# A fused scan and expert kernel: expert numbers and first rows loaded into registers one by one, not in groups per turn

## The edit

The group load at `r == 0` is gone on SyncE, TensorE and VectorE. Each tile's value is loaded by a load of its own, at the place in the step where it is used: on TensorE one ahead of the gate and up products and one ahead of the down product, on VectorE one ahead of the tile's places and weights, on SyncE one ahead of the load of the tile's rows. On TensorE that makes 16 values in a turn instead of 11, on VectorE 8 instead of 11, on SyncE 8 as before.

```diff
--- before.py
+++ after.py
@@ -1201,11 +1201,14 @@
 
             return not isinstance(i, int) or (0 <= i - lag < NTILE)
 
-        def load_many(engine, row, most):
-
-            return nc.values_load_multi_w_load_instructions(
+        def load_one(engine, row, most):
+
+            return nc.values_load(
                 row, engines=[engine], min_val=0, max_val=most,
-                skip_runtime_bounds_check_because="the table is worked out from counts and its tiles end at the last")[1]
+                skip_runtime_bounds_check_because="the table is worked out from counts and its tiles end at the last")
+
+        def expert_of(engine, tile):
+            return load_one(engine, tab_row[0:1, 0, bass.ds(LAG + tile, 1)], E - 1)
 
         NC = 2
         x1_d, rows_d = after.x1_d, after.rows_d
@@ -1232,19 +1235,16 @@
             for par in range(2):
                 sp.wait_ge(after.scattered[par], 16 * TS * TOPK * (NCH - 2) // 2 + 16)
 
-            first_rows = []
-
             def step(i, r):
 
-                if r == 0:
-                    first_rows[:] = load_many(mybir.EngineType.SP, tab_row[0:1, 1, bass.ds(LAG + i, 8)], E * CAP - P)
                 if valid(i, 0):
+                    first_row = load_one(mybir.EngineType.SP, tab_row[0:1, 1, bass.ds(LAG + i, 1)], E * CAP - P)
 
                     wait(sp, tx_full, i - XR + 1)
 
                     sp.sem_inc(after.seen, 1)
                     wait(sp, places_done, i - XR + 1)
-                    sp.dma_start(xg[:, r % XR, :], rows_d[bass.ds(first_rows[r], P), :]).then_inc(xg_landed[r % XR], 16)
+                    sp.dma_start(xg[:, r % XR, :], rows_d[bass.ds(first_row, P), :]).then_inc(xg_landed[r % XR], 16)
                 if isinstance(i, int) and i < NCH:
                     load_x(sp, i)
 
@@ -1322,11 +1322,7 @@
             pe.wait_ge(s_w, 16 * (E // 4))
             pe.wait_ge(tab_back, 1)
 
-            experts_of = []
-
             def step(i, r):
-                if r == 0:
-                    experts_of[:] = load_many(mybir.EngineType.PE, tab_row[0:1, 0, bass.ds(i, 8 + LAG)], E - 1)
                 if valid(i, 0):
 
                     pe.wait_ge(xg_landed[r % XR], 16 * (i // XR + 1) if isinstance(i, int) else (i - r % XR) * 4 + 16)
@@ -1337,7 +1333,7 @@
                 if valid(i, 1):
 
                     q = (r + 1) % 2
-                    e = experts_of[r + LAG - 1]
+                    e = expert_of(mybir.EngineType.PE, i - 1)
                     pe.wait_ge(xgT_done, i)
                     wait(pe, thm_done, i - 2)
                     for k in range(KD):
@@ -1355,7 +1351,7 @@
                 if valid(i, 3):
 
                     q = (r + 1) % 2
-                    e = experts_of[r + LAG - 3]
+                    e = expert_of(mybir.EngineType.PE, i - 3)
                     pe.wait_ge(hT_done, i - 2)
                     wait(pe, y_done, i - 4)
                     pe.matmul(td_ps[:, q, :], hT[:, q, :], wd[:, bass.ds(e, 1), :], start=True, stop=True).then_inc(td_full, 1)
@@ -1580,14 +1576,10 @@
             ve.tensor_copy(C, px[:, 1, 0:E]).then_inc(after.px_free[1], 1)
             ve.memset(half, -0.5)
             ve.wait_ge(tab_back, 1)
-            of_tile = []
-
             def step(i, r):
-                if r == 0:
-                    of_tile[:] = load_many(mybir.EngineType.DVE, tab_row[0:1, 0, bass.ds(i, 8 + LAG)], E - 1)
                 if valid(i, 1):
 
-                    slot, x_slot, e = (r - 1) % YR, (r - 1) % XR, of_tile[r + LAG - 1]
+                    slot, x_slot, e = (r - 1) % YR, (r - 1) % XR, expert_of(mybir.EngineType.DVE, i - 1)
                     ve.wait_ge(xg_landed[x_slot], 16 * ((i - 1) // XR + 1) if isinstance(i, int)
                                else (i - 1 - x_slot) * 4 + 16)
                     ve.sem_inc(after.seen, 1)
```

## The computation

```python
h = softmax(x @ router_weight.T)                     # (4096, 32)
_, top_idx = top_k(h + e_score_bias, 6)
top_w = take(h, top_idx); top_w /= clip(top_w.sum(-1))
gate, up = split(einsum('th,eih->tei', x, gate_up_proj))
y = einsum('tei,ehi->teh', silu(gate) * up, down_proj)
out = einsum('teh,te->th', y, combine(top_idx, top_w)) + shared_out
x = layernorm(x + out)
```

## The kernel as it stood

| | |
|---|---|
| median of 3 runs | 1781.07 us (1780.36 to 1781.36) |
| profiled execution | 1782.37 us, span 1780.5 us |
| TensorE matmul busy | 1259.6 us, 71% |
| VectorE busy | 1450.3 us, 81% |
| ScalarE busy | 864.4 us, 49% |
| GpSimd busy | 1162.1 us, 65% |
| TensorE busy from 1380 to 1480 us | 92.83 us of 100, at a granted clock of 1.00 |
| VectorE busy in the same stretch | 57.63 us of 100 |

### Its profile

The page is one execution under the profiler, slowest core; times in us unless marked ns, Lnnn a source line. Parts: engine busy times, 40 slices in busy tenths (PEclk is TensorE's granted clock), DMA queues, the critical chain, the costliest instruction groups (busy, mean ns, idle before and its releaser), DMA issues. The chain is left out here.

```text
span 1780.5 us, 25379 instructions
## 1 busy us (share of the span) xinstructions
PE 1259.6 (71%) x5848; PEld 898.3 (50%) x5911; DVE 1450.3 (81%) x2776; ACT 864.4 (49%) x1722; POOL 1162.1 (65%) x790
## 2 busy tenths in 40 slices
PE   6557566667648567666765856645899999999894
PEld 2334344435425434443443544544677777777552
DVE  3899999999999999999999998983555555555576
ACT  4656556566655555655655554422333333333222
POOL 1646656669749848956965985856666555555786
PEclk9777788679689689777977957666999999999997
DMA  8012012103102302301310321518665555555665
GB/s 280 31 36 83 1 31 66 36 32 123 66 24 99 99 1 87 123 11 54 120 47 15 118 76 68 214 38 296 199 192 179 166 166 164 164 163 161 253 224 198
DMA packets 103881, 200.53 MB, mean 113 GB/s; under 512 B 16497, under 2 KB 63729, under 8 KB 102769
## 3 DMA queue, kind: packets, MB, share of 16 engines
q1 hardware_dynamic: 82768, 133.42, 24.2%
q0 software_dynamic: 21024, 66.09, 10.0%
HBM read 124.74 MB, written 74.71 MB: 112 GB/s over the span
## 5 line engine op out<-in xcount | busy, mean ns | idle before, releaser
L924 POOL TENSOR_TENSOR dbu<-dtu,bb 128x1024 f32<-128x1024 f32 x256 | 603.9, 2359 | 305.4 <-DVE hc L1012 300.9
L1003 DVE TENSOR_TENSOR_SCAN h<-da_ps,carry,dbu 128x512 f32<-128x512 f32 x512 | 627.1, 1265 | 32.5 <-ACT da_ps L848 24.9
L848 ACT ACTIVATE da_ps<-early_room,a_neg 128x512 f32<-128x512 f32 x512 | 348.8, 681 | 333.5 <-DVE h L1003 331.4
L751 PE MATMUL y_ps<-identity,hc 128*128 128x128 f32 x2048 | 344.8, 325 | 122.4 <-DVE hc L1012 121.5
L751 PEld LDWEIGHTS y_ps<-identity,hc 128*128 128x128 f32 x2048 | 309.7, 171 | 40.1 <-issue 25.5
L1451 POOL DMA_INDIRECT results<-g,place x224 | 215.3, 961 | 170.7 <-issue 103.4
L728 PE MATMUL px<-early_room 128*128 128x512 f32 x576 | 304.9, 659 | 14.1 <-issue 7.0
L1012 DVE TENSOR_TENSOR hc<-h,cb_ps 128x1024 f32<-128x1024 f32 x256 | 307.6, 1202 | 6.3 <-PE cb_ps L740 2.6
L740 PE MATMUL cb_ps<-bc,sel 128*128 128x512 bf16 x194 | 90.1, 464 | 296.4 <-DVE hc L1012 296.4
L740 PEld LDWEIGHTS cb_ps<-bc,sel 128*128 128x128 bf16 x256 | 26.4, 103 | 517.3 <-DVE hc L1012 502.0
L1344 PE MATMUL ps<-early_room,gT 128*128 x896 | 233.1, 383 | 0.9 <-DVE gT L1604 0.8
(11 more groups left out here) (191 smaller groups left out, 1531.8 us busy)
## 6 DMA issues: line engine op xcount, KB each, us to landing
xg<-expert_rows SPq DMA_DIRECT2D x224, 160.0 KB
bb<-b_rows SPq DMA_DIRECT2D x128, 256.0 KB, 3.3
early_room<-results SPq DMA_DIRECT2D x32, 768.0 KB, 4.6
early_room<-guT_d SPq DMA_DIRECT2D x8, 1024.0 KB, 14.3
expert_rows<-pads POOLq DMA_DIRECT2D x2, 2560.0 KB, 10.5
early_room<-xT_d SPq DMA_DIRECT2D x8, 512.0 KB, 3.8
xr<-x_d SPq DMA_DIRECT2D x8, 512.0 KB, 5.2
x_rows<-x SPq DMA_DIRECT2D x8, 512.0 KB, 4.2
```

What stands on the lines that cost most here:

```text
L751: mm = pe.matmul(y_ps[:, t, m * P:(m + 1) * P], hc[:, s % 2, m, t * P:(t + 1) * P], ident[:], is_transpose=True, start=(s % NST == 0 and m ...
L848: act.activation(da_ps[:, m, :], dt[par][:, mt, :], ACT.Exp, scale=a_neg[:, mt, n:n + 1]).then_inc(da_full, 1)
L924: pool.tensor_tensor(dbu[:, s % 2], dtu[:, MH * half:MH * (half + 1), :], bb[:, n, :].unsqueeze(1).to_broadcast([P, MH, CH]), ALU.mult).th ...
L1003: ve.tensor_tensor_scan(h[:, s % HR, m, :], da_ps[:, m, :], dbu[:, s % 2, m, :], carry[:, n, m0 + m:m0 + m + 1], ALU.mult, ALU.add).then_i ...
```

## A guess before measuring

TensorE was taken to bound the expert-tile loop; some 23 of 26 turns, saving 0.9 to 1.2 us each, made 21 to 28 us, hence 1759 us predicted, range 1749 to 1796 us.

## Measured

Run time went up by 0.7%.

The changed kernel took 1795.16 us (median of 4 runs, 1793.37 to 1795.79) against 1781.21 us for the kernel before beside it: a ratio of 1.007, with a 95% interval of 1.0057 to 1.0083. That is 14 us slower. The profiled execution took 1795.79 us, its span is 1794.0 us.

The account below looks back on a forecast made before the run.

Parts of the forecast that it names:

- The array bounds the loop: In the loop over expert tiles, TensorE bounds the kernel; its only listed wait is 1.04 us a turn at the transposes.
- That pause disappears: At the turn of eight tiles, the branch and one load are left, which should be hidden for the most part.
- A single load is at most 0.2 us: On TensorE's sequencer, in every tile: two loads, an estimated 0.4 us in 1.62 us, hidden by its 0.8 us lead.
- 21 to 28 us gained: Over the loop's 26 turns, some 23 are bound by the wait; each gains 0.9 to 1.2 us.
- The other side: On TensorE's sequencer, 0.8 us a load makes 1.8 us a tile against 1.62; about 1794 us; slower had chance 0.31.
- The loads on SyncE and VectorE lie off the path: VectorE pauses 1.8 us a turn but has idle time; its pause ends where TensorE's first product is due.

## Looking back

### Why the prediction was wrong

The prediction was that the changed kernel would be faster, 1759 us; it is 14 us slower than the kernel before. The main cause is that TensorE's sequencer (the part of the engine that loads registers, works on them, waits, branches and issues the matmuls) ran out of time: with two single loads for every tile it had 14.86 us of work for a turn of eight tiles, for which the array, which does the matmuls, needs 13.0. In 200 us of the loop a single gap between the sequencer's records (loads, register operations, semaphores, branches) was over 0.2 us, against 100 in the kernel before. With the loads put back into one group on TensorE alone, and single loads kept on VectorE and SyncE, the kernel took 1780.92 us against 1782.07 for the kernel before, so the whole loss lies on TensorE. With a third load for every tile it took 1880.43 us, 0.41 us for each load added to the loop; with the down product using the register that the gate and up product had loaded, where one turn holds both, it took 1766.39 us. Both loads moved ahead of the transposes gave 1792.75 us, 2.4 us less than in their own places: the number of loads decides, and their place hardly matters.

Point by point:

- **The array bounds the loop, and at each turn it pauses 1.04 us for the group load and the branch.** Right for the kernel before. The group load took 1.49 us in the sequencer's record, the branch 0.21 us.
- **That pause disappears.** Right. From 1380 to 1580 us the wait at the transposes fell from 14.5 us to nothing that is listed for the array; 3.4 us, 14 times, are left at the gate and up product behind it. A turn now costs some 0.4 us beyond an ordinary tile (2.17 us against 1.73 to 1.90) in place of 1.2.
- **A single load is at most 0.2 us, two are 0.4 us in a period of 1.62 us, and the sequencer, some 0.8 us ahead of the array, hides them.** This is the step that failed, by the size of two terms. A single load took 0.303 us (median of 448), as eleven values in one load took 1.49 us, not eleven times as long: if the time grows evenly with the values, these two give an estimated 0.12 us for a further value and 0.18 us that is paid once per instruction. With the register work and the issue around it, a load cost 0.41 us in a full sequencer. And the sequencer's other work was hardly counted: of the 14.86 us of a turn, 16 loads at 0.41 us are 6.6 us, which leaves 8.3 us, or 1.0 us a tile with the branch, where the prediction's only figure was 0.2 us for the issue of a tile's matmuls. The changed kernel's records give the same two prices without that sum: 0.395 us for a load, and 8.8 other records a tile at 0.118 us, 1.0 us. Then 1.0 + 0.8 = 1.8 us a tile exceeds the array's 1.62 us. It took both errors: with loads at 0.2 us it would be 1.4 us a tile, with other work at 0.2 us it would be 1.0 us. And a lead over the array hides one delay, not a shortfall that comes back in every tile.
- **21 to 28 us gained.** The gain at the turn was there. It was given back in small pieces: seven tiles of eight cost some 0.1 to 0.25 us more each, so a turn grew from 14.39 to 14.86 us.
- **The other side, which the prediction gave as its strongest rival: if one load costs 0.8 us, two loads and 0.2 us of issue need 1.8 us a tile, and the kernel takes 1794 us.** The measured time is 1795.16 us, and the limit, a full sequencer, is what came true; the price is not, as 0.8 us is more than two and a half times the 0.30 us of a load. That the time fits so well is luck: two errors cancel, a load too dear (0.8 us against 0.41) and a sequencer otherwise almost idle (0.2 us a tile against 1.0). The trace of the kernel before held the missing term: from 1380 to 1580 us its sequencer has 919 records for 112 tiles that are neither loads nor branches, 8.2 a tile, 0.046 us long in the mean, with a median gap of 0.08 us, which makes an estimated 1.0 us a tile.
- **The loads on SyncE and VectorE lie off the path.** Right: with those alone the ratio to the kernel before was 0.9991 (0.9982 to 1.0001), although VectorE's pause at the turn (25.4 us in 200) fell to 12.0 us.

The Trainium skill, "Runtime: NRT & Kernel Launch", section "Instruction fetch mechanics", speaks of a floor of about 20 cycles for each instruction that a sequencer issues, and of about 200 ns for each register that a load fills, in bulk too. On the first the trace agrees that issue has a price in itself: no two of the records of TensorE's sequencer follow each other by less than 0.05 us after the end of the first. No run here counts it in cycles. On the second it differs: the table here lies in SBUF, and the loads measured 0.303 us for one value and 1.49 us for eleven, so one value costs more than that figure and a further value less; the measurement decides.

### What to carry to other kernels

Count the sequencer as an engine of its own: the records of its register loads, register operations, waits and branches followed one another without overlap in these traces, with the issue of the matmuls in the same time, and none of it shows in busy time. Before splitting a group load, multiply the price of one load by their number per tile and add the rest of the sequencer's work; if the sum exceeds the array's time per tile, every further load is paid in full (0.41 us each from 16 to 24 a turn), wherever it stands. Around that point it is paid in part: from 10 to 16 a turn it was (14.86 - 13.78) / 6 = 0.18 us each. The remedy was to keep a loaded value in its register where the same turn uses it again: ten loads a turn gave 1766.39 us where one group load a turn gave 1782.07 and sixteen single ones gave 1795.16.

### What the runs showed of the hardware

- A load of one value from SBUF into a register took 0.303 us on TensorE's sequencer, 0.305 on VectorE's and 0.268 on SyncE's; eleven values in one load took 1.49 and 1.51 us on the first two. Eight values in one load took 1.90 us on SyncE, 0.24 us a value, so grouping saved much less there. Why SyncE differs wasn't tried.
- A full sequencer does not show as idle time of TensorE. With two loads a tile TensorE was counted busy for 98.47 us of 100 with 490 matmuls, with one load a tile for 98.58 us with 523. The number of matmuls in a stretch and the time from one tile to the next tell the two apart, busy time doesn't.
- The loop's branch took 0.208 us on TensorE's sequencer (median of 26), 0.056 us on VectorE's and 0.045 us on ScalarE's and SyncE's.
- A sequencer with room to spare can still stop the array: in the kernel before, the group load occupied it for 1.49 us in one piece, and TensorE paused 1.04 us at every turn, though from 1380 to 1580 us the sequencer had about a third of its time left (gaps of over 0.2 us make 65 us of 200).
- With one load a tile, three tiles around the turn still ran at 1.77 to 2.04 us. By the 0.41 us a load and 8.3 us of other work, a turn of ten loads needs an estimated 12.4 us of sequencer against 13.0 us of array (8 times 1.63), and it took 13.78 us. So little room is left to catch up after a branch; that reading is worked out, and no run tried it.
